# Attention with the maxima turned one step ahead, and the products with the probabilities issued per batch

**Profiler page.** The page is one execution under the profiler, slowest core; times in us unless marked ns, Lnnn a source line. Parts: engine busy times, 40 slices in busy tenths (PEclk is TensorE's granted clock), DMA queues, the critical chain, the costliest instruction groups (busy, mean ns, idle before and its releaser), DMA issues. The chain is left out here.

```text
span 1475.6 us, 30737 instructions
## 1 busy us (share of the span) xinstructions
PE 1128.7 (76%) x10206; PEld 1009.1 (68%) x10206; DVE 849.3 (58%) x2634; ACT 616.9 (42%) x1309; POOL 420.4 (28%) x450
## 2 busy tenths in 40 slices
PE   6613899889889664698898986786049999999970
PEld 5502787777777554587777775675049999999970
DVE  5047366776785487667777774665224444444426
ACT  0002155665564222256666662222036565565630
POOL 6501544554552000211112100466202222222220
PEclk9755977997995586779999996665569999999995
DMA  8851445654564232656655552342368888888838
GB/s 248 157 143 38 105 96 119 116 118 102 119 124 73 61 114 60 153 114 130 127 119 121 135 101 64 113 140 92 80 173 239 242 241 243 241 249 239 241 114 276
DMA packets 171147, 213.28 MB, mean 145 GB/s; under 512 B 42042, under 2 KB 137402, under 8 KB 170876
## 3 DMA queue, kind: packets, MB, share of 16 engines
q1 hardware_dynamic: 156284, 189.79, 51.5%
q0 software_dynamic: 9024, 18.53, 4.5%
q10 hardware_dynamic: 5696, 3.13, 0.9%
HBM read 144.22 MB, written 55.34 MB: 135 GB/s over the span
## 5 line engine op out<-in xcount | busy, mean ns | idle before, releaser
L687 DVE TENSOR_REDUCE qkv_w_nm<-qkv_w_s_ps 69x6 f32<-69x414 f32 x256 | 147.3, 576 | 174.1 <-PE qkv_w_s_ps L798 173.6
L600 ACT ACTIVATE qkv_w_pt<-qkv_w_st_ps 69x414 f32<-69x414 f32 x256 | 131.1, 512 | 226.5 <-PE qkv_w_st_ps L831 226.4
L798 PE MATMUL qkv_w_s_ps<-qkv_w_ks,qkv_w_qs 96*69 96x140 f32 x1536 | 171.1, 254 | 12.5 <-DMA qkv_w_ks<-parts_scratch 11.9
L1614 PE MATMUL moe_down<-moe_w,moe_ht 128*128 128x192 f32 x1008 | 170.6, 327 | 0.0
L1614 PEld LDWEIGHTS moe_down<-moe_w,moe_ht 128*128 128x128 f32 x1008 | 162.9, 191 | 0.0
L845 PE MATMUL qkv_w_o_ps<-qkv_w_pt,qkv_w_vp 69*32 69x69 f32 x3072 | 160.0, 246 | 0.0
L1501 POOL DMA_INDIRECT y_scratch<-moe_y,moe_place x84 | 80.8, 961 | 267.9 <-DVE moe_y L1568 256.0
L595 ACT ACTIVATE qkv_w_qs<-qkv_w_mt_ps,qkv_w_parity 24x414 fp32r<-24x414 f32 x256 | 139.1, 590 | 39.2 <-PE qkv_w_mt_ps L822 36.1
L798 PEld LDWEIGHTS qkv_w_s_ps<-qkv_w_ks,qkv_w_qs 96*69 96x69 f32 x1536 | 135.0, 157 | 27.6 <-DMA qkv_w_ks<-parts_scratch 10.8
L1533 ACT ACTIVATE moe_ht<-moe_up,moe_b 128x256 f32<-128x256 f32 x252 | 105.4, 471 | 109.6 <-PE moe_up L1605 107.3
L831 PE MATMUL qkv_w_st_ps<-qkv_w_qs,qkv_w_ks 128*69 128x140 f32 x768 | 109.6, 257 | 48.8 <-ACT qkv_w_qs L595 45.6
(11 more groups left out here) (223 smaller groups left out, 2598.5 us busy)
## 6 DMA issues: line engine op xcount, KB each, us to landing
moe_w<-w2T_dram SPq DMA_DIRECT2D x42, 576.0 KB, 4.1
qkv_w_qs<-parts_scratch SPq DMA_DIRECT2D x192, 105.0 KB, 4.2
qkv_w_ks<-parts_scratch SPq DMA_DIRECT2D x192, 105.0 KB, 4.1
moe_raw<-w1T_dram SPq DMA_DIRECT2D x42, 384.0 KB
moe_raw<-w1T_dram SPq DMA_DIRECT2D x84, 192.0 KB
parts_scratch<-qkv_w_high SPq DMA_DIRECT2D x32, 420.0 KB, 2.4
parts_scratch<-qkv_w_low SPq DMA_DIRECT2D x32, 420.0 KB, 2.6
moe_xr<-queue_scratch SPq DMA_DIRECT2D x42, 193.0 KB, 2.6
```

What stands on the lines that cost most here:

```text
L600: act.activation(pt[s % 2][:, :, :], st_ps[s % 2][0:SEQ, 0:6 * PITCH].rearrange("p (h t) -> p h t", t=PITCH)[:, :, 0:SEQ], ACT.Exp, scale= ...
L687: dve.tensor_reduce(nm[b2][:, 6 * half:6 * half + 6], s_ps[half][0:SEQ, 0:6 * PITCH].rearrange("p (h t) -> p h t", t=PITCH)[:, :, 0:SEQ], ...
L798: mm = pe.matmul(s_ps[half][0:SEQ, PITCH * j:PITCH * j + 2 * PITCH], qs[k][0:PARTS, p, x, PITCH * b:PITCH * b + SEQ], ks_all[k][0:PARTS, a ...
L1614: mm = pe.matmul(down[j % 2][:, 0:C], ht[k][:, s, P * j:P * j + P], w2[t % 3][:, s, :], start=(s == 0), stop=(s == 5))
```

**Old kernel.**

| what | before |
|---|---|
| median of 3 runs | 1508.02 us (1489.01 to 1539.79) |
| the profiled execution: its time, its span | 1477.33 us, 1475.6 us |
| TensorE matmul busy in the span | 1128.7 us (76%) |
| VectorE busy | 849.3 us (58%) |
| ScalarE busy | 616.9 us (42%) |
| GpSimd busy | 420.4 us (28%) |
| mean granted TensorE clock | 0.824 |

**Task.**

```python
q = q * cos + _rotate_half(q) * sin          # first attention only
k = k * cos + _rotate_half(k) * sin
attn = jnp.einsum('bhqd,bhkd->bhqk', q, k) * scale
attn = jax.nn.softmax(attn, axis=-1)         # 12 heads of 16 channels, 69 x 69 each
out = jnp.einsum('bhqk,bhkd->bhqd', attn, v)
```

**Modification.** ScalarE copies the maxima of the next batch in the odd step, ahead of that step's exponential; in the kernel before it copied those of the same batch in the even step. TensorE turns them in the odd step, after the scores and the projection and ahead of `weights`. The products with the probabilities (`values`) of both halves of the batch before are issued in the even step, and none in the odd step; `pt` has four buffers where it had two.

```diff
-        pt = [m.sb(f"pt{k}", [SEQ, 6, SEQ]) for k in range(2)]
+        pt = [m.sb(f"pt{k}", [SEQ, 6, SEQ]) for k in range(4)]
...
+                def max_rows(b_no):
+                    c, b = b_no // CHUNK_B, b_no % CHUNK_B
+                    act.wait_ge(mt_done, b_no + 1)
+                    if c >= 3:
+                        act.wait_ge(st_done, 8 * (c - 2))
+                    else:
+                        act.wait_ge(stack_zero[c], 1)
+                    for x in range(2):
+                        act.activation(qs[c % 3][PARTS:PARTS + 2 * HEADS, :, x, PITCH * b:PITCH * b + SEQ],
+                                       mt_ps[0:2 * HEADS, 0:SEQ].unsqueeze(1).to_broadcast([2 * HEADS, PAIRS, SEQ]),
+                                       ACT.Copy, scale=parity[:, x:x + 1]).then_inc(mt_out, 1)
+
+                max_rows(0)
                 for c in range(CHUNKS):
                     if c + 2 < CHUNKS:
                         x_high(c + 2)
                     for s in range(8):
-                        g, b = 8 * c + s, s // 2
-                        if s % 2 == 0:
...
+                        g = 8 * c + s
+                        if s % 2 == 1 and g // 2 + 1 < BATCH:
+                            max_rows(g // 2 + 1)
                         act.wait_ge(st_done, g + 1)
-                        after(act, pv_done, g - 1)
-                        act.activation(pt[s % 2][:, :, :],
+                        after(act, pv_done, g - 3)
+                        act.activation(pt[s % 4][:, :, :],
...
-                                       pt[half][:, j, :], start=True, stop=True, tile_position=(0, 2 * HD * place))
+                                       pt[g % 4][:, j, :], start=True, stop=True, tile_position=(0, 2 * HD * place))
                     mm.then_inc(pv_done, 1)
 
+                turned_max(0)
                 for g in range(8 * CHUNKS):
                     c, s = g // 8, g % 8
-                    if s % 2 == 0:
-                        turned_max(g // 2)
                     if g + 3 < 8 * CHUNKS:
                         score(g + 3)
                     if s in VALUE_AT and c + 1 < CHUNKS:
                         project_v(c + 1, VALUE_AT[s])
                     if s in QK_AT and c + 2 < CHUNKS:
                         project_qk(c + 2, QK_AT[s])
+                    if s % 2 == 1 and g // 2 + 1 < BATCH:
+                        turned_max(g // 2 + 1)
                     weights(g)
-                    if g > 0:
+                    if g > 0 and s % 2 == 0:
+                        values(g - 2)
                         values(g - 1)
-                values(8 * CHUNKS - 1)
+                for g in range(8 * CHUNKS - 2, 8 * CHUNKS):
+                    values(g)
```

**Effect.** New time over old: 1.0401, so slower.

| what | before | after |
|---|---|---|
| median of 4 runs | 1523.9 us (1489.01 to 1540.42) | 1558.68 us (1552.87 to 1564.17) |
| span of the profiled execution | 1475.6 us | 1562.3 us |
| mean granted TensorE clock in it | 0.824 | 0.754 |
| first attention, first projection to last product | 344.8 us | 367.1 us |
| second attention, the same | 300.0 us | 360.3 us |

The kernel became slower: the ratio is 1.0401, with a 95% interval of 1.0269 to 1.0533. This ratio leaves out the executions of the kernel before that lay over 1.5% above its fastest; against the median of all four it would be 1558.68 / 1523.9 = 1.023. The spans differ by 86.7 us, more than the medians, since the profiled execution of the kernel before (1477.33 us) was faster than all four; 82.7 us of it lie in the two attentions.

A forecast was written before the change was run, and what follows sets the result against it. TensorE, nearly never idle in both attentions, was taken as the bound, waiting mostly for ScalarE's copies of the maxima. Hiding most of 45.6 to 70.5 us was to save about 52 us of 1508 us: 1456 us, range 1425 to 1490.

The forecast's parts named there:

- The wait for the copies: Both attentions, TensorE waiting for ScalarE's copies of the maxima: of 45.6 to 70.5 us, 10 to 20 us stay.
- 40 to 60 us saved in all: Sum over both attention stages: 40 to 60 us saved, say 52 us of 1508 us.
- With four buffers for them nothing new is waited for: Products with the probabilities: as many as before, no new wait; exponentials queue behind copies, their reader a whole step later.
- The share of time at the lower clock taken as unchanged: TensorE in the attentions: share of time at clock 0.50 unchanged; little gained there, the wait being nearly hidden already.
- The strongest way to a slower kernel: Second attention: denser work lowers the clock, 56 us more, less some 19 saved in the first; about 1545 us; slower 0.05.

The follow-up runs named there:

- the first four experiments: Changed kernel with result taken out first, 1413.39 us; kernel before with products of a batch alone, 1495.99; with early maxima alone, 1615.18; changed kernel with pauses filled, 1475.27.

**Why the prediction was wrong.**

The main cause: in odd steps the change puts two copies ahead of the exponential, and so ahead of the activation behind it that empties the only projection buffer. TensorE now stands for that buffer in three even steps of a chunk, 1.26 us on average and 111.0 us in all where it was 2.1 us, and its granted clock is at half speed for more of the time. With that one activation moved ahead of the copies and the exponential, and TensorE's order as changed, the kernel took 1413.39 us instead of 1558.68 us.

- **The wait for the copies, 45.6 to 70.5 us, would nearly go.** Right: by the matmuls it fell from 45.6 to 4.3 us, where 10 to 20 us had been left for it.
- **40 to 60 us saved in all.** The mechanism was sound as far as it went, and the sum failed for what it left out. With the result taken out first, the same change runs at 1413.39 us. That is 60 us below the fastest execution of the kernel before on that chip (1473.85 us at a granted clock of 0.833, against 0.832 to 0.845), and 128 us below its median there (1541.86 us); part of the 128 us is a higher clock. The kernel before with only the result taken out first was not run.
- **"With four buffers for them nothing new is waited for; exponentials queue behind the copies, but their reader comes a whole step later."** This is the step that failed. I followed the readers of the exponential, and not the third thing in ScalarE's queue: the emptying of the projection buffer, behind the exponential. Its reader is slack, but its buffer is wanted by TensorE in the very next step. The timeline of one such step has the numbers: 1.08 us of copies, new there, and 0.51 us of exponential before the buffer is emptied, and a pause of 1.50 us. So the new wait, put at nothing, came to 111.0 us.
- **The share of time at the lower clock taken as unchanged.** Wrong, and the larger part of the loss. The mean over an attention went from 0.83 to 0.75 in the first and from 0.94 to 0.69 in the second, as a mix of the levels 1.00 and 0.50. With throwaway matmuls where TensorE pauses, everything else kept, it was 0.96 and 0.99 and the time 1475.27 us: 83 us of the 1558.68 us are the clock. The other 62 us down to 1413.39 us, with the buffer emptied first, are the pauses themselves, since the clock there (0.88 and 0.97) was no higher than with the filling. The measured 4% are mostly the clock as well: at a like clock the change costs only 1 to 2%.
- **The strongest way to a slower kernel: denser work takes the clock down for the second attention, about 1545 us.** Near in time by luck, wrong in direction. The clock fell where TensorE had become less busy (227.77 of 280 us against 252.77 us), in the second attention mostly right behind a pause of 1.4 to 1.5 us (seven of nine falls), and was higher again when the pauses were taken out or filled.

Which half of the change did it: the early maxima alone, with the products half by half as before, took 1615.18 us, and the products of a batch alone 1495.99 us. The Trainium skill, "TensorE: Matmul & The Clock Gate", section "A second HAM failure mode: psum-queue depth-cycling", tells of a kernel that went through its PSUM buffers so that TensorE "micro-idles between MM groups frequently enough" that its clock swings between the two levels. The changed kernel agrees: pauses of mostly 1.4 to 1.5 us for one PSUM buffer, and 20 us stretches with a mean clock between 0.50 and 1.00.

Open stays what brings the clock back. With the early maxima alone, emptying the buffer first did not do it: that kernel took 1560.35 us and stood at 0.50 for 170 us without idle time, while four throwaway matmuls ahead of the projections, without the emptying first, brought 1476.24 us at a clock of 1.00 through most of both attentions. The clock was lost at waits there too (2.1 to 3.0 us); what differs is how long it then stayed low, 139 to 204 us against 3 to 75 us in the second attention of the changed kernel. And the products of a batch alone had 101.6 us of waits at a mean clock of 0.819, the changed kernel 115.3 us at 0.754. So pauses are not the whole account of the clock. For what this change lost to it, both ways of removing them, emptying first and filling, raised it; whether the filling does so by closing the pauses or by the length of its matmuls, no run tells apart.

**What to carry to other kernels.**

When work is moved ahead in one engine's queue, list everything behind it there, not only its own readers: a cheap activation that empties a single buffer can be the most urgent one. Put the emptying of a single buffer first and work with slack last. Where a trace shows TensorE's clock at both levels in one stage, price a new pause twice, for itself and for the matmuls at half speed, and try filling it with throwaway matmuls to tell the two apart.

**What the runs showed of the hardware.**

- The lower clock can last with TensorE fully busy: 170.00 of 170 us busy at a granted clock of 0.50 (1.2 GHz), with the maxima early, the products half by half and the projection emptied first. Busy time in the records alone did not tell whether the clock would return. It had fallen there at waits of 2.1 to 3.0 us, in the changed kernel mostly at waits of 1.4 to 1.5 us, and in the kernel with the early maxima alone twice behind waits of 0.77 to 0.86 us.
- Adding work made two kernels faster: 1558.68 to 1475.27 us, and 1615.18 to 1476.24 us.
- The kernel before has no one time: in the seven runs beside the first four experiments it took 1473.85 us at a mean granted clock of 0.833 and 1554.42 us at 0.745, the others lying between. The filled kernels, with the clock held, spread by 3 and 7 us. The changed kernel took 1553 to 1564 us at 0.754 to 0.764, and the kernel before 1537 to 1554 us in runs at 0.745 to 0.763, so at a like clock the change costs only 1 to 2% (the two were not run beside each other).
